# Maxima of the opening sections taken a query tile at a time: four banks, one VectorE operation

### What does this kernel compute?

```python
def _gqa(x, qw, qb, kw, kb, vw, vb, ow, ob):
    q = (x @ qw + qb).reshape(B, S, N_HEADS, HEAD_DIM).transpose(0, 2, 1, 3)
    ...
    scores = jnp.einsum('bhqd,bhkd->bhqk', q, k) / np.sqrt(HEAD_DIM).astype(np.float32)
    attn = jax.nn.softmax(scores, axis=-1)
    out = jnp.einsum('bhqk,bhkd->bhqd', attn, v)
    ...
src = x + _gqa(x, qw, qb, kw, kb, vw, vb, ow, ob)
src = _rmsnorm(src, norm1_w)
src = src + _moe(src, gate_w, w1, w2)
return _rmsnorm(src, norm2_w)
```

### Which lines change?

In the two opening sections a query tile's scores against all 1024 keys, for both row groups, go into four banks, and the tiles use the lower and the upper four banks in turn. One VectorE operation reduces the four banks to two columns of `m_tok`, and the columns of `mpart` and their joining are no longer used there. The batches keep the old functions. The diff, whole:

```diff
--- before.py
+++ after.py
@@ -1255,6 +1255,26 @@
                 dve.tensor_reduce(mpart[:, col:col + 1], PS[:, MAX_AT + (i + r) % MAX_BANKS, :], AX,
                                   ALU.max).then_inc(F["mxd"], 1)
 
+        def opening_tensor(pe):
+
+            for n in range(2 * NT):
+                p, qt = divmod(n, NT)
+                if n >= 2:
+                    pe.wait_ge(F["mxd"], n - 1)
+                for half in range(2):
+                    for r in range(2):
+                        rows = slice(TILE * r, TILE * r + SHIFT)
+                        ins = pe.matmul(PS[:, 4 * (n % 2) + 2 * r + half, :], q_op[rows, p, qt * P:(qt + 1) * P],
+                                        k_op[rows, 0, half * HALF:(half + 1) * HALF], start=True, stop=True)
+                        ins.then_inc(F["mx"], 1)
+
+        def opening_vector(dve):
+            by_row = m_tok[:, :].rearrange("p (r m) -> p r m", r=2)
+            for n in range(2 * NT):
+                dve.wait_ge(F["mx"], 4 * (n + 1))
+                dve.tensor_reduce(by_row[:, :, n:n + 1], banks(4 * (n % 2), 4).rearrange("p (r m k) -> p r m k", r=2, m=1),
+                                  AX, ALU.max).then_inc(F["mxd"], 1)
+
         def tokens_vector(dve, k):
             dve.wait_ge(F["mxd"], (k + 1) * NM)
             if k:
@@ -2069,9 +2089,7 @@
                     dve.wait_ge(filled, len(f_fills))
                     take_values(dve)
                     rests(dve)
-                for n in range(NP):
-                    maxima_vector(dve, 0, n)
-                tokens_vector(dve, 0)
+                opening_vector(dve)
                 shift_vector(dve, 0, 0)
                 end_section(dve, "dve", first)
 
@@ -2190,9 +2208,9 @@
                             pe.wait_ge(weights_in, 16 * FIRST_LOADS)
                         piece_tensor(pe, piece, False, True, spare=True)
                     pe.wait_ge(ld[0], 16 * SLOT_LOADS)
-                for n in range(NP):
-                    maxima_tensor(pe, 0, 0, n)
-                shift_tensor(pe, 0)
+                opening_tensor(pe)
+                pe.wait_ge(F["mxd"], 2 * NT)
+                pe.transpose(PS[0:REP * NT, 7, 0:P], m_tok[:, :], ident[:, :]).then_inc(F["mt"], 1)
                 end_section(pe, "pe", first)
 
                 def batch(b, tail, more):
```

### Where does the old version spend its time?

The page is one execution under the profiler, slowest core; times in us unless marked ns, Lnnn a source line. Parts: engine busy times, 40 slices in busy tenths (PEclk is TensorE's granted clock), DMA queues, the critical chain, the costliest instruction groups (busy, mean ns, idle before and its releaser), DMA issues.

```text
span 3861.1 us, 67261 instructions
## 1 busy us (share of the span) xinstructions
PE 3265.3 (85%) x23994; PEld 1880.6 (49%) x23994; DVE 2821.0 (73%) x8213; ACT 1916.6 (50%) x3607; POOL 974.6 (25%) x938
## 2 busy tenths in 40 slices
PE   4777777489898898987999999999789898898987
PEld 3666667222225234255676767766422225234255
DVE  4877887688884876824787878878788885866723
ACT  2333332168784774852333333333178784765852
POOL 3545445110110200000454545555210110200000
PEclk7777777689999999998999999999799999999998
DMA  2010110100010000000000000000100010000000
GB/s 63 1 34 0 33 33 1 58 24 14 8 30 8 5 27 7 2 1 6 29 1 1 1 1 1 1 1 29 29 24 19 3 30 8 14 18 7 2 1 22
DMA packets 64943, 57.97 MB, mean 15 GB/s; under 512 B 14496, under 2 KB 48480, under 8 KB 64608
## 3 DMA queue, kind: packets, MB, share of 16 engines
q1 hardware_dynamic: 64608, 53.68, 5.3%
HBM read 40.94 MB, written 12.19 MB: 14 GB/s over the span
## 4 chain that ended last, share of the span: by engine, by line
PE 58%; DVE 24%; ACT 6%; issue 6%; POOL 2%; DMA 2%; SPq 1%; PEldq 0%; DVEq 0%; another core or an unknown queue 0%; ACTq 0%; PEld 0%; POOLq 0%
DVE mpart L1255 11%; PE ps L1322 8%; PE ps L1752 6%; PE ps L1453 6%; PE ps L1724 6%; PE ps L1464 6%; PE ps L1310 5%; PE ps L1240 5%; PE ps L1738 3%; DVE work L690 3%; ACT probs L1438 3%; PE ps L1637 3%; DVE best L687 2%; PE ps L564 2%; PE ps L588 2%
## 5 line engine op out<-in xcount | busy, mean ns | idle before, releaser
L1255 DVE TENSOR_REDUCE mpart<-ps 128x1 f32<-128x512 f32 x2048 | 1256.2, 682 | 156.5 <-PE ps L1240 144.6
L1438 ACT ACTIVATE probs<-ps 128x512 f32<-128x512 f32 x2048 | 1112.8, 597 | 428.4 <-PE ps L1310 382.7
L1322 PE MATMUL ps<-probs,v_aug 128*32 128x256 f32 x8192 | 665.7, 398 | 22.8 <-ACT attT L1430 13.4
L1240 PE MATMUL ps<-k_op,q_op 62*128 62x512 bf16 x2048 | 422.7, 409 | 156.3 <-DVE mpart L1255 135.4
L1310 PE MATMUL ps<-q_op,k_op 64*128 64x512 bf16 x2048 | 410.3, 396 | 72.2 <-SPq L150 26.2
L1777 ACT ACTIVATE c_p<-ps,c_shift 128x128 f32<-128x128 f32 (+7 forms) x256 | 189.6, 741 | 566.0 <-DVE c_shift L1817 565.8
L1502 DVE SCALAR_TENSOR_TENSOR src<-ps,wt,src 128x128 f32<-128x128 f32 x512 | 144.2, 345 | 419.1 <-PE ps L1464 419.1
L1880 POOL TENSOR_TENSOR c_p<-c_p,c_rec 128x128 f32<-128x128 f32 (+7 forms) x256 | 293.3, 1146 | 241.0 <-DVE c_rec L1824 240.3
L1310 PEld LDWEIGHTS ps<-q_op,k_op 64*128 64x128 bf16 x2048 | 99.4, 93 | 507.8 <-ACT probs L1438 402.5
L1752 PEld LDWEIGHTS ps<-c_pT,c_v 128*128 128x128 f32 x2304 | 286.4, 192 | 60.1 <-issue 58.4
L1322 PEld LDWEIGHTS ps<-probs,v_aug 128*32 128x32 f32 x8192 | 164.5, 108 | 294.5 <-issue 224.6
(11 more groups left out here) (251 smaller groups left out, 4712.7 us busy)
## 6 DMA issues: line engine op xcount, KB each, us to landing
q_op<-q_dram SPq DMA_DIRECT2D x384, 32.0 KB
v_win<-v_dram SPq DMA_DIRECT2D x32, 320.0 KB, 7.2
q_dram<-q_part SPq DMA_DIRECT2D x24, 256.0 KB, 2.1
k_op<-k_dram SPq DMA_DIRECT2D x64, 48.0 KB
v_dram<-v_tok SPq DMA_DIRECT2D x4, 512.0 KB, 3.5
f_w<-in_L_ffn_w SPq DMA_DIRECT2D x2, 1024.0 KB
k_op<-k_dram SPq DMA_DIRECT2D x64, 32.0 KB
q_op<-sh SPq DMA_DIRECT2D x128, 4.0 KB, 1.7
```

Source lines behind the costliest of these rows:

```text
L1240: pe.matmul(PS[:, MAX_AT + (i + r) % MAX_BANKS, :], q_op[rows, 2 * u + p, qt * P:(qt + 1) * P], k_op[rows, u, half * HALF:(half + 1) * HAL ...
L1255: dve.tensor_reduce(mpart[:, col:col + 1], PS[:, MAX_AT + (i + r) % MAX_BANKS, :], AX, ALU.max).then_inc(F["mxd"], 1)
L1322: ins = pe.matmul(PS[32 * h:32 * h + 32, 6, cols], v_aug[:, kt, u, :], probs[:, g % 2, h, cols], start=(kt == 0 and part == 0), stop=(kt = ...
L1438: act.activation(probs[:, g % 2, h, :], PS[:, i % SCORE_BANKS, :], ACT.Exp, scale=scale).then_inc(F["p"], 1)
```

### How fast was the old version?

| | |
|---|---|
| time, median of 3 runs | 3858.79 us (3858.19 to 3864.36) |
| the profiled execution's own time | 3862.85 us |
| its span in the profile | 3861.1 us |
| mean granted TensorE clock | 0.912 |
| busy PE / DVE / ACT / POOL | 3265.3 / 2821.0 / 1916.6 / 974.6 us |
| all VectorE maxima of 128x512 (L1255), openings and batches | x2048, 1256.2 us busy, mean 682 ns |
| their matmuls (L1240) | x2048, 422.7 us busy, mean 409 ns |
| chain that ended last, largest engines | PE 58%, DVE 24%, ACT 6% |

### What was predicted before the run?

VectorE was taken to bound the two openings, with all its saving on the path: 7.05 + 6.65, about 13.7 us off 3858.79 us, giving 3845.0 us, between 3840.5 and 3850.0.

### Did it help?

New time over old: 0.9953, so close to no change.

The changed kernel took 3842.69 us (median of 7 runs, 3834.28 to 3846.21) against 3858.79 us before (7 runs, 3843.62 to 3868.3). The medians lie 16.1 us apart. The ratio of the runs is 0.9953 with a 95% interval of 0.9936 to 0.9971, which is 18 us less (11 to 25 us). The forecast was 3845.0 us.

A forecast was written before the change was run, and what follows sets the result against it.

The forecast's parts named there:

- VectorE sets the pace, its maxima follow each other without gaps: Both openings of the expert blocks: VectorE's 64 gapless maxima, 44.40 and 44.01 us, set the time; nothing else is late.
- Some 155 ns of an operation are fixed, 48 fewer save 7.5 and 7.1 us: Openings' maxima: 512 more elements cost 535 ns, about 155 ns is fixed; 16 for 64 saves 7.5 and 7.1 us.
- The forecast length of the new maxima: Each opening: sixteen maxima of 2048 elements at 2295 ns take 36.7 us, or 36.9 with small gaps.
- The separate operation that joined the two halves of a row: After the maxima of each opening: the pairwise maximum goes, saving 0.25 us with its gap.
- The later start of the first maximum: Start of each opening: the first maximum waits for four matmuls instead of one, starting about 0.7 us later.
- Two sets of banks hide TensorE at the low clock: Openings: a tile's four matmuls, at most about 1.25 us, hide behind the other tile's 2.3 us of VectorE.
- The prediction's strongest way to the other side: Openings: worse two-row reads or unhidden TensorE; at 3.0 us a tile, 48 us an opening, near 3866 us; slower had 0.03.

### Why was the prediction near in size, and wrong about most of the cause?

**The main cause.** Most of the gain comes from TensorE's matmuls being hidden, not from fewer operations. Before, the openings' score tiles went round three banks. A pair of matmuls (0.65 us at 1.2 GHz in the chain of waits) had to wait for the maximum of the previous pair's first tile (0.69 us), so with 0.05 us of issue two maxima took 1.39 us, where VectorE by itself needs 1.20. With a fourth bank in that ring and nothing else changed, the 64 maxima of an opening took 38.36 us instead of 44.40 and 44.01. The change has two sets of four banks and hides the matmuls as well; its 16 wide maxima take 35.26 us. Of the 9.1 us by which the maxima of the first opening became shorter, 6.0 us are the hiding and 3.1 us the fewer operations; in the second it is 5.7 and 3.1 of 8.8.

**"VectorE sets the pace, its maxima follow each other without gaps": this step failed.** The loop through three banks set it. The timeline merged the 64 operations into one row and named no idle time between them. But a window that the prediction itself had read, in the middle of the second opening, showed VectorE busy for 4.59 us of 5.00. In a longer window of the first opening it was busy for 27.77 us of 30.00 before, and for the whole 30.00 with the fourth bank or with the change. Even this idle time, some 0.10 us a pair, is only half of the 0.19 us that the fourth bank saved on each pair. An operation's recorded length hides the other half: 686 ns was the length of one of the 64, and it looks like their pace (44.40 us by 64, 694 ns). Where the data are there, the same operation starts every 600 ns, since the next one begins some 85 ns before the recorded end of the one ahead; an operation that must wait for its matmuls has no such overlap.

**"Some 155 ns of an operation are fixed, 48 fewer save 7.5 and 7.1 us": the term was wrong in what it stood for.** The figure came from recorded lengths of maxima in the causal attention (690 ns for 512 elements, 1225 for 1024), which don't follow each other back to back. Three kernels have them in a row with VectorE full: 64 maxima of 512, with the fourth bank, take 38.36 us; 32 of 1024, the change with each wide operation split in two, take 36.29; 16 of 2048, the change itself, take 35.26. From the second to the third, 16 operations fewer save 1.03 us, which is 64 ns for each; from the first to the second, 32 fewer save 2.07 us, 65 ns each. So 48 fewer save 3.1 us. The Trainium skill, page "Vector Engine (DVE) Microarchitecture Reference", section "Measured stream behaviour on trn2", gives about 75 ns per instruction after queue overlap, from streams of integers; the 64 to 65 ns of these f32 maxima are somewhat less.

**Why the size came out nearly right.** The forecast length of the new maxima was 36.9 us and they took 35.26, since the overlap of neighbours was left out. The old length was read from the trace and held whatever its cause. So the difference of the two, 7.5 us, was low by 1.6 us in the first opening, and by the same in the second (8.75 for 7.1). What the old 44 us were made of did not enter the sum. That the fixed 155 ns seemed to explain them was luck: 64 recorded lengths of 690 ns are 44.2 us, almost what the loop took, and 48 times 155 ns are 7.4 us. For another change of the same section, a ring of four banks in the kernel before, the same reasoning would have forecast no gain, where 16 us in the runs (ratio 0.9959, 0.9934 to 0.9983) and 11.5 us in the openings' traces were to be had.

**The smaller terms.** The separate operation that joined the two halves of a row, which the change drops, was put at 0.25 us and had cost 0.26 (its 0.22 us and what lay around it). The later start of the first maximum, which now waits for four matmuls, was put at 0.7 us against it. In the first opening it started 1.11 us after the first matmul instead of 0.65, so 0.5 us; in the second, where the clock still stood at the upper level, 0.68 instead of 0.43, so 0.25 us. All of it lay on the path: the openings became 8.9 and 8.8 us shorter from first matmul to first score, and the forecast was 7.05 and 6.65.

**"Two sets of banks hide TensorE at the low clock": held.** Four matmuls took 1.04 us beside 2.2 us of VectorE, and VectorE had no gap. The prediction's strongest way to the other side, that they would not hide or that the two-row form reads worse, didn't come: the two-row form takes 2283 ns for 2048 elements where 2295 were estimated. How much hangs on the hiding shows in the changed kernel with one set of four banks, where nothing hides: it was 0.53% slower than the kernel before (3881.11 us).

**The whole time.** Measured were 18 us (11 to 25) less. The two traces give 17.7 us from the openings. The profiled executions differ by 23.8 us, and the rest of that lies in code that the change doesn't touch: 3.2 us ahead of the first expert block, 0.6 us between the first opening's first score and the second opening, 2.3 us behind the second. What made these differ is not shown; executions of one kernel differ by more.

### What carries over to other kernels?

A row of operations without idle time between them is not yet a full engine: compare the pace (stretch divided by count) with the pace of the same operation where its inputs are ready, and read the busy share of a window. Where a producer's and a consumer's operations hand banks to each other, count what each waits for; a ring one bank too short puts the producer's time into the loop, and a slower clock of the producer makes it visible: here a pair took 1.17 to 1.20 us with matmuls of 0.39 us, and 1.39 us with matmuls of 0.61. Try the extra buffer before the wider operation: one bank more in the kernel before gave about two thirds of the openings' gain (11.5 of 17.7 us in the traces).

The Trainium skill, page "Perfetto Trace Analysis", section "Optimization Strategy", says that one gap which repeats on the engine that should be saturated can mean too little room for the next tile. This case agrees: VectorE should have been full and was idle for 2.23 us of 30.00, and one bank more closed the gaps (30.00 us busy of 30.00) and shortened the stretch by 6.0 us.

### What did the runs show of the hardware?

A VectorE maximum over banks whose data are ready starts some 85 ns before the recorded end of the one ahead: 2283 ns long, but one every 2.20 us (35.26 less 2.28, over 15). This holds over one, two and four banks and over two rows in one operation: lengths of 682, 1215 and 2283 ns stand against a pace of 598, 1131 and 2199 ns. In that pace 512 elements more cost 533 ns.

TensorE's granted clock stood at 0.50 in the openings up to the batch, but for their first microseconds: from 735.00 to 785.00 us and from 2761.00 to 2808.00 us before, from 735.00 to 772.50 us and from 2747.00 to 2785.60 us after. The shorter opening brought no return to 2.4 GHz within it.
